# A message once per chunk, kept in a ring, and the last 24 sums of a first graph layer in float32

### What is the reference?

```python
h = jnp.maximum(_layernorm(x, axis=-1), 0.0)          # x: (3125, 256)
ei = jnp.concatenate([h[src], edge_attr], axis=-1)    # edge_attr: (50000, 64)
core = jnp.maximum(ei @ W1 + b1, 0.0) @ W2 + b2
gate = jax.nn.sigmoid(ei @ Wg + bg)
msg = gate * core
agg = jax.ops.segment_sum(msg, dst, num_segments=h.shape[0])
out = agg + h                                         # then a layer norm, and the second layer
```

### Which lines change?

The stages that make a message (edge inputs, inner activation, gate, core, message) run once per chunk, 196 times, in the order of the chunks. The message goes into slot `c % 32` of a ring of 32 slots. The stages that sum run once per block, 220 times; a block reads its message from the ring, at a slot number `slot_i` that ScalarE, VectorE and (for the last 24) TensorE load into a register. Block b's sum stands in the pipeline where it stood, so the last 24 sums come after the last chunk. For those the high and low parts are not formed: VectorE makes a float32 one-hot `hot_late` by comparison, and TensorE multiplies it with the float32 message in the ring. SyncE, ScalarE, VectorE and TensorE run the edge phase as straight code in place of loops; GpSimd keeps its loop, over 196 chunks. Setup tiles share their memory with the ring, so VectorE waits for two earlier stores ahead of the phase. The setup has four more small products and one more copy, for gather indices by chunk (`src_chunk`).

```diff
+MSGS = 32
+LATE = WINDOWS - 1
...
-        chunk_i = sb(ctx, "chunk_i", [1, BLOCKS], i32)
+        slot_i = sb(ctx, "slot_i", [1, BLOCKS], i32)
...
-            msg = sb(l0, "msg", [P, 2, 2 * HID], f32)
+            hot_late = sb(l0, "hot_late", [P, 2, 2, P], f32)
+            msg = sb(l0, "msg", [P, MSGS, 2 * HID], f32)
...
+        def chunks_and_blocks(engine, stages):
+            for u in range(max(count + lag for _, lag, count in stages)):
+                for stage, lag, count in stages:
+                    if 0 <= u - lag < count:
+                        stage(u - lag)
...
-            def load_edges(k, q):
-                b = SLOTS * k + q
-                after(sp, ea_lo_done, b - SLOTS + 1)
-                c = sp.value_load(chunk_i[0:1, ds(b, 1)], min_val=0, max_val=CHUNKS - 1)
+            def load_edges(c):
+                slot = c % SLOTS
+                after(sp, ea_lo_done, c - SLOTS + 1)
...
-                    g.tensor_copy(idx[:, half, :, :], src_col[:, ds(b, SLOTS), :]).then_inc(idx_done, 1)
+                    g.tensor_copy(idx[:, half, :, :], src_chunk[:, ds(b, SLOTS), :]).then_inc(idx_done, 1)
...
-            with pool.Fori(0, (BLOCKS - SLOTS) // (2 * SLOTS)) as k:
+            with pool.Fori(0, (CHUNKS - SLOTS) // (2 * SLOTS)) as k:
...
-            def high_message(k, q):
-                b = SLOTS * k + q
+            def high_message(b):
+                m = act.value_load(slot_i[0:1, ds(b, 1)], min_val=0, max_val=MSGS - 1)
                 act.wait_ge(msg_done, b + 1)
                 after(act, sum_ready, b - 1)
-                s.copy(msg_hi[:, q % 2, :, :].rearrange("p i f -> p (i f)"), msg[:, q % 2, :]).then_inc(msg_hi_done, 1)
+                s.copy(msg_hi[:, b % 2, :, :].rearrange("p i f -> p (i f)"), msg[:, ds(m, 1), :].rearrange("p o f -> p (o f)")).then_inc(msg_hi_done, 1)
...
-            pipeline(act, [(split_edges, 0), (one_hot, 4), (distances, 3), (relu_inner, 2), (high_message, 4), (gates, 3)], BLOCKS, SLOTS)
+            chunks_and_blocks(act, [(split_edges, 0, CHUNKS), (one_hot, 4, CHUNKS), (distances, 3, CHUNKS), (relu_inner, 2, CHUNKS),
+                                    (high_message, 4, CHUNKS), (gates, 3, CHUNKS)])
...
-                after(dve, msg_lo_done, b - 1)
-                v.tensor_tensor(msg[:, q % 2, :], bank[4 + q % 2][:], gate[:, q % 2, :], ALU.mult).then_inc(msg_done, 1)
+                after(dve, msg_lo_done, c - MSGS + LATE + 1)
+                v.tensor_tensor(msg[:, c % MSGS, :], bank[4 + c % 2][:], gate[:, c % 2, :], ALU.mult).then_inc(msg_done, 1)
...
+            def low_message(b):
+                if b >= CHUNKS:
+                    for i in range(2):
+                        last = v.tensor_scalar(hot_late[:, b % 2, i, :], iota_node[:], rel_col[:, b, i:i + 1], None, ALU.is_equal)
+                    last.then_inc(hot_late_done, 1)
+                    return
+                m = dve.value_load(slot_i[0:1, ds(b, 1)], min_val=0, max_val=MSGS - 1)
                 dve.wait_ge(msg_hi_done, b + 1)
-                v.tensor_tensor(msg_lo[:, q % 2, :, :].rearrange("p i f -> p (i f)"), msg[:, q % 2, :],
-                                msg_hi[:, q % 2, :, :].rearrange("p i f -> p (i f)"), ALU.subtract).then_inc(msg_lo_done, 1)
+                v.tensor_tensor(msg_lo[:, b % 2, :, :].rearrange("p i f -> p (i f)"), msg[:, ds(m, 1), :].rearrange("p o f -> p (o f)"),
+                                msg_hi[:, b % 2, :, :].rearrange("p i f -> p (i f)"), ALU.subtract).then_inc(msg_lo_done, 1)
...
-            pipeline(dve, [(message, 3), (low_relu, 2), (add_gate, 2), (low_edges, 0), (low_message, 3), (add_sums, 4)],
-                     BLOCKS, SLOTS)
+            dve.wait_ge(steps_out, 2 * HEADS * 16)
+            dve.wait_ge(row_out, 32)
+            chunks_and_blocks(dve, [(message, 3, CHUNKS), (low_relu, 2, CHUNKS), (add_gate, 2, CHUNKS), (low_edges, 0, CHUNKS),
+                                    (low_message, 3, BLOCKS), (add_sums, 4, BLOCKS)])
...
+            def sum_messages(b):
+                if b >= CHUNKS:
+                    m = pe.value_load(slot_i[0:1, b:b + 1], min_val=0, max_val=MSGS - 1)
+                    pe.wait_ge(msg_done, CHUNKS)
+                    pe.wait_ge(hot_late_done, b - CHUNKS + 1)
+                    for i in range(2):
+                        last = mm(bank[6 + b % 2][:, 0:HID], hot_late[:, b % 2, i, :],
+                                  msg[:, ds(m, 1), i * HID:(i + 1) * HID].rearrange("p o f -> p (o f)"), i == 0, i == 1)
+                    last.then_inc(sum_ready, 1)
+                    return
...
-            pipeline(pe, [(edge_inputs, 0), (sum_messages, 3), (core, 1)], BLOCKS, SLOTS)
+            chunks_and_blocks(pe, [(edge_inputs, 0, CHUNKS), (sum_messages, 3, BLOCKS), (core, 1, CHUNKS)])
```

More of the change, by code:

```diff
@@ L37 @@
 BROWS = 4
+MSGS = 32
+LATE = WINDOWS - 1
 FIRST_COL = HEADS * BATCH - 2
 FAR_APART = 2.0 ** 100
-assert CHUNKS % 2 == 0 and BLOCKS % SLOTS == 0 and BLOCKS % KEEP == 0 and KEEP % BROWS == 0
+assert CHUNKS % (2 * SLOTS) == SLOTS and MSGS % SLOTS == 0 and MSGS > LATE + 4 and BLOCKS % KEEP == 0 and KEEP % BROWS == 0
 def build(nc, x, src, dst, etype, ea, w1, wg, b_cat, w2, b2, ln0, query_col, wqkv, b_qkv, rel, wo, b_o, ln1, out):
@@ L95, in build @@
             gath = sb(l0, "gath", [P, SLOTS, 2, 2 * HID], f32)
[L96 to L102, removed]
             w_edge_hi = sb(l0, "w_edge_hi", [P, 2 * HID], f32r)
             w_edge_lo = sb(l0, "w_edge_lo", [P, 2 * HID], f32r)
-            w2_sb = sb(l0, "w2_sb", [P, 2, HID], f32)
             w2_hi = sb(l0, "w2_hi", [P, 2, HID], f32r)
             w2_lo = sb(l0, "w2_lo", [P, 2, HID], f32r)
-            b_cat_sb = sb(l0, "b_cat_sb", [P, 2 * HID], f32)
-            b2_sb = sb(l0, "b2_sb", [2 * SHARES, HID], f32)
             b2_parts = sb(l0, "b2_parts", [2 * SHARES, HID], f32r)
-            node_row = sb(l0, "node_row", [P, 2, 2 * HID], f32)
             ea_in = sb(l0, "ea_in", [P, SLOTS, CHUNK], f32)
@@ L122, in build @@
             hot = sb(l0, "hot", [P, 2, 2, P], f32r)
-            nat_i = sb(l0, "nat_i", [HALF_C, 3, 2, CHUNK], i32)
-            nat_f = sb(l0, "nat_f", [HALF_C, 3, 2, CHUNK], f32)
+            hot_late = sb(l0, "hot_late", [P, 2, 2, P], f32)
             ends_i = sb(l0, "ends_i", [HALF_C, 3, 2], i32)
@@ L130, in build @@
             last_b = sb(l0, "last_b", [HALF_C, 2], f32)
-            iota_b = sb(l0, "iota_b", [HALF_C, BLOCKS], f32)
-            upto = sb(l0, "upto", [HALF_C, HALF_C], f32)
+            src_chunk = sb(l0, "src_chunk", [P, CHUNKS, 2], i32)
             ones_c = sb(l0, "ones_c", [P, CHUNK], f32)
-            passed = sb(l0, "passed", [HALF_C, 2, BLOCKS], f32)
-            chosen = sb(l0, "chosen", [HALF_C, 2, BLOCKS], f32)
             win_f = sb(l0, "win_f", [1, BLOCKS], f32)
             neg_off = sb(l0, "neg_off", [1, BLOCKS], f32)
-            row_b = sb(l0, "row_b", [HALF_B, 2, 2, 2, CHUNK], bf16)
+            pro = ExitStack()
+            with pro:
+                dst_row = sb(pro, "dst_row", [HALF_B, 2, CHUNK], f32)
+                far_row = sb(pro, "far_row", [HALF_B, 2, CHUNK], f32)
+                step_row = sb(pro, "step_row", [HALF_B, 2, CHUNK + 1], f32)
+                w_node = sb(pro, "w_node", [P, 2, 2 * HID], f32)
+                w_node_hi = sb(pro, "w_node_hi", [P, 2, 2 * HID], f32r)
+                w_node_lo = sb(pro, "w_node_lo", [P, 2, 2 * HID], f32r)
+                w_edge = sb(pro, "w_edge", [P, 2 * HID], f32)
+                w2_sb = sb(pro, "w2_sb", [P, 2, HID], f32)
+                b_cat_sb = sb(pro, "b_cat_sb", [P, 2 * HID], f32)
+                node_row = sb(pro, "node_row", [P, 2, 2 * HID], f32)
+                nat_i = sb(pro, "nat_i", [HALF_C, 3, 2, CHUNK], i32)
+                nat_f = sb(pro, "nat_f", [HALF_C, 3, 2, CHUNK], f32)
+                passed = sb(pro, "passed", [HALF_C, 2, BLOCKS], f32)
+                chosen = sb(pro, "chosen", [HALF_C, 2, BLOCKS], f32)
+                row_b = sb(pro, "row_b", [HALF_B, 2, 2, 2, CHUNK], bf16)
+                iota_b = sb(pro, "iota_b", [HALF_C, BLOCKS], f32)
+                upto = sb(pro, "upto", [HALF_C, HALF_C], f32)
+                b2_sb = sb(pro, "b2_sb", [2 * SHARES, HID], f32)
+            msg = sb(l0, "msg", [P, MSGS, 2 * HID], f32)
         l1 = ExitStack()
@@ L239, in build @@
                              "sum_ready", "sum_added"))
+        hot_late_done = sem("hot_late_done")
         beta_added, beta1_added, n1_done, scaled_done, x1_done = (
@@ L344, in _ @@
             pipeline(sp, [(store_rows, 0)], WPAD, 2)
-            def load_edges(k, q):
-                b = SLOTS * k + q
-                after(sp, ea_lo_done, b - SLOTS + 1)
-                c = sp.value_load(chunk_i[0:1, ds(b, 1)], min_val=0, max_val=CHUNKS - 1)
+            def load_edges(c):
+                slot = c % SLOTS
+                after(sp, ea_lo_done, c - SLOTS + 1)
                 chunk = ea[ds(c, 1), :, :].rearrange("o d e -> (o d) e")
```

(134 more changed lines are left out.)

### What does the profiler show before the change?

One profiled execution on the slowest core, in us unless ns is written; L12 is line 12 of the kernel. 1 busy time (PEld: TensorE's weight loads), 2 busy tenths in 40 slices (PEclk: granted clock), 3 DMA queues, 4 the chain that ended last, 5 costly groups with the idle time before them and its releaser, 6 DMA issues. The chain is left out here.

```text
span 1895.1 us, 46044 instructions
## 1 busy us (share of the span) xinstructions
PE 1660.5 (88%) x11647; PEld 1543.2 (81%) x11647; DVE 1617.6 (85%) x3652; ACT 1047.8 (55%) x2325; POOL 1040.0 (55%) x1079
## 2 busy tenths in 40 slices
PE   6979999999999999996096999889899899899844
PEld 3779999999999999996085888788788788788633
DVE  5569999999999999999874799888888788888887
ACT  1468888888888888885453444343343343343114
POOL 0056666666566666665714766565565565565164
PEclk6989999999999999998598999999999999999978
DMA  4466666666666666662227877576576576676513
GB/s 130 153 188 186 185 188 185 185 186 184 188 185 185 186 183 188 184 186 85 98 97 248 251 205 213 169 208 185 170 208 179 170 207 181 178 200 190 195 51 102
DMA packets 165698, 333.74 MB, mean 176 GB/s; under 512 B 31015, under 2 KB 101384, under 8 KB 165092
## 3 DMA queue, kind: packets, MB, share of 16 engines
q0 software_dynamic: 70400, 231.64, 42.6%
q1 hardware_dynamic: 95204, 101.16, 16.9%
HBM read 307.63 MB, written 25.06 MB: 176 GB/s over the span
## 5 line engine op out<-in xcount | busy, mean ns | idle before, releaser
L456 POOL DMA_INDIRECT gath<-edge_in_tab,idx x440 | 464.2, 1055 | 301.3 <-DVE gate_in L864 230.5
L469 POOL DMA_INDIRECT kept_more<-kv_tab,idx x176 | 173.4, 985 | 145.4 <-DVE weighted L1029 87.1
L1128 PE MATMUL bank<-w_lo,relu_hi 128*128 128x256 f32 x880 | 249.4, 283 | 0.0
L1128 PE MATMUL bank<-w_hi,relu_lo 128*128 128x256 f32 x880 | 249.3, 283 | 0.0
L1128 PE MATMUL bank<-w_hi,relu_hi 128*128 128x256 f32 x880 | 249.3, 283 | 0.0
L1128 PE MATMUL bank<-weighted,hot 128*128 128x260 f32 x880 | 238.7, 396 | 4.4 <-DVE agg L1060 4.4
L606 ACT ACTIVATE relu_hi<-bank 128x512 fp32r<-128x512 f32 x220 | 131.7, 599 | 141.6 <-PE bank L1128 141.6
L1128 PEld LDWEIGHTS bank<-weighted,hot 128*128 128x128 f32 x880 | 172.4, 197 | 34.5 <-DVE hot L1038 6.3
L1131 PE MATMUL bank<-ident,gath 128*128 128x128 f32 x880 | 168.8, 274 | 23.9 <-DVE ea_parts L851 13.3
L469 POOL DMA_INDIRECT hs<-kv_tab,idx x132 | 141.9, 1075 | 80.5 <-DVE weighted L1029 47.9
L873 DVE TENSOR_TENSOR msg<-bank,gate 128x512 f32<-128x512 f32 x220 | 152.1, 692 | 33.3 <-PE bank L1128 17.2
(11 more groups left out here) (266 smaller groups left out, 5018.9 us busy)
## 6 DMA issues: line engine op xcount, KB each, us to landing
ea_in<-in_ea SPq DMA_DIRECT2D x440, 64.0 KB
block_row<-row_tab SPq DMA_DIRECT2D x440, 64.0 KB
gath<-edge_in_tab,idx POOLq DMA_INDIRECT x440
kv_tab<-qkv_row SPq DMA_DIRECT2D x26, 258.0 KB, 2.5
edge_in_tab<-node_row SPq DMA_DIRECT2D x26, 256.0 KB, 2.0
xs<-in_x SPq DMA_DIRECT2D x1, 3328.0 KB, 15.5
rows_tab<-xs SPq DMA_DIRECT2D x1, 3328.0 KB, 9.3
rows_tab<-hs SPq DMA_DIRECT2D x1, 3328.0 KB, 10.9
```

Source lines behind the costliest of these rows:

```text
L456: g.indirect_dma_start(gath[:, q, i, :], None, edge_in_tab, bass.IndirectOffsetOnAxis(ap=idx[:, half, q, i:i + 1], axis=0)).then_inc(gath_ ...
L469: g.indirect_dma_start(kept(u, 0, KVW)[:, i, :], None, kv_tab, bass.IndirectOffsetOnAxis(ap=idx1[:, half, u % BATCH, i:i + 1], axis=0)).th ...
L1128: return nc.tensor.matmul(out_, lhsT=lhs, rhs=rhs, start=start, stop=stop)
```

### How fast was the old version?

| what | value |
|---|---|
| time, median of 3 executions | 1894.05 us (1893.74 to 1898.3) |
| the profiled execution, its own time | 1896.89 us |
| its span in the profile | 1895.1 us |
| PE, PEld, DVE busy | 1660.5, 1543.2, 1617.6 us |
| ACT, POOL busy | 1047.8, 1040.0 us |
| share of the DMA engines in the edge phase (500 to 700 us) | 0.64 |
| instruction queue q14 | 74 packets, 0.61 MB |
| instruction queue q8 | 20 packets, 0.33 MB |

### What was expected?

TensorE was taken to bound the edge phase. 1894 us less 85 for removed messages, plus 31 for late sums and 1 for setup, gave 1841 us, 8 times in 10 between 1824 and 1862.

### Did it help?

Faster: a run takes 3.6% less time than it did.

The changed kernel took 1826.55 us (median of 4 executions, 1823.15 to 1830.16) beside 1894.81 us for the kernel before on the same chip: a ratio of 0.9637, 95% interval 0.9612 to 0.9662. It is faster by 3.6%. The prediction was 1841 us, with 1824 to 1862 as its range.

The account below looks back on a forecast made before the run.

Parts of the forecast that it names:

- The message work of 24 blocks: Edge phase: removing message work of 24 of 220 blocks, all on TensorE's path at 3.53 us each, saves 84.7 us.
- The 24 late sums: End of edge phase: 24 sums come back at 1.3 us each, some register loads in the open, adding 31 us.
- a ring of dependences: Late sums: add, one-hot, sum, add two blocks on; one turn takes 2.3 us for two blocks, 1.2 us a block.
- The other 196 steps: Edge phase: the remaining steps keep their 30 matmuls and so their 3.53 us each.
- 1 us had been put down for the setup: Setup: its extra products and copy add an estimated 1 us.
- The rival: Edge phase: TensorE or VectorE waits 0.3 us per chunk, 59 us back, ending at 1900 us; chance of slower 0.05.
- TensorE's stall: End of gathers: TensorE's 13.34 us idle stays, as GpSimd's add still starts after the last gather.
- The step that failed: Whole kernel: the sum from 1894 us had terms only for messages, late sums and setup, none for the second layer.

### Why was the prediction right, and what it missed?

**The main cause.** The kernel is faster because 24 of 220 blocks no longer make a message in a phase that TensorE bounds. The edge phase went from 785.33 to 732.41 us, 52.9 of the 67.0 us between the two profiled executions, and no part of that comes from the straight code: with straight code alone it took 786.62 us. Another 14.3 us come from a loop of the second layer that the change does not touch.

**The message work of 24 blocks was priced at TensorE's period, 3.53 us a block, 84.7 us in all.** Right as far as the sum shows. The price came from 1700 matmuls in 200 us with TensorE never idle, and 30 matmuls a block. No run takes this work away by itself; the 52.9 us that were gained, the 28.5 us of the late sums and the 3.5 us of slower steps (both below) add up to 84.9 us.

**The 24 late sums were priced at 1.2 us by a ring of dependences (add, one-hot, sum) and taken at 1.3 us, 31 us.** The size was right, and the first figure was the better one. They took 28.45 us, 1.19 us each. One-hot 0.47 us, add 0.42 us and 0.32 to 0.38 us of waiting for TensorE make up a block on VectorE. That the ring sets the pace is not shown: TensorE too is recorded as busy for 18.24 of 19 us there. With the high and low parts put back for these sums alone they took 44.7 us, 1.86 us each, and the kernel 1846.01 us.

**The other 196 steps were to keep their time.** Nearly. They lost 0.02 us each, 3.5 us by block 180, and the first sum came 1.4 us later where 1 us had been put down for the setup. Of 84.7 - 28.5 = 56.2 us the edge phase kept 52.9 us.

**The rival: the written-out programs starve an engine, 59 us back.** It did not come. The loaded code went from 0.94 to 2.03 MB, yet TensorE had 1701 matmuls in 200 us with straight code alone.

**TensorE's stall while VectorE's subtract stands beside GpSimd's long add was to stay.** Right, 12.84 us of idle TensorE against 13.34 us.

**The step that failed: the sum let everything outside the edge phase keep its time.** The block loop of the second layer, with the same instructions, took 719.20 us in place of 733.47 us, and these 14.3 us are nearly all of the 14.5 us between the predicted 1841 us and the measured 1826.55 us. The cause is where VectorE's code for that loop lies. Putting 98 empty instructions at the start of VectorE's program made the unchanged kernel's loop 717.17 us long and the kernel 1.25% faster (ratio 0.9875). With 158 of them in the changed kernel its loop went back to 733.38 us and the kernel to 1842.27 us, close to the 1841 us of the prediction.

How the place acts can be followed in the traces. In a bad place VectorE waits 0.45 us twice per 20 blocks in the loop's body, once of it just ahead of the loop's turn, and somewhat longer at the turn: 3.66 us on average over eight turns against 3.38 us. TensorE is idle through the turn, 29.4 us over the eight turns before the change and 24.3 us after it. After some turns its granted clock is 0.50 (1.2 GHz) and four matmuls take 2.07 us in place of 1.13 us. In the kernel before that happened at or right behind all eight turns, in the changed kernel at five. Ten blocks with such a turn take 38.0 us on average in the changed kernel, and with the clock kept 35.4 us. So a turn that keeps the clock is worth 2.6 us, of which 0.4 us is shorter idle time of TensorE.

The profiles of the other four kernels bear this out. Where the loop took 717 to 719 us (the kernel before with straight code alone, the same kernel with 98 empty instructions, the changed kernel with the late sums by parts) the clock stayed at three, three and four of the eight turns, with 23.8 to 24.1 us of idle TensorE; where it took 733.38 us, at none, with 29.0 us. Each of these counts is from one execution. The length of the idle time alone did not sort the turns: one of 2.88 us in the changed kernel lost the clock, and one of 3.40 us in the changed kernel with the late sums by parts kept it. Why a given place is good or bad stays open.

So the time was forecast within its range because the change's own part was sized well: 54 us were forecast for the edge phase and 52.9 us measured. That the unforeseen 14.3 us still left the total inside the range, 2.5 us from its lower end, is owed to the width of the range and not to anything the prediction knew. The same change made at equal place of the code moves the edge phase by 52 to 53 us (785.33 to 732.05 us, and 784.79 to 732.41 us). The whole kernel is then less than 3.6% faster: 2.8% with both in the bad place (1842.27 us against 1897.81 us, ratio 0.9719), and an estimated 2.4% with both in the good one (0.9637 / 0.9875 = 0.976).

### What carries over to other kernels?

Where one engine has no idle time in a stretch, price a removed piece by that engine's period, and price what comes back by the slowest turn of the engines that depend on each other. The net of the two was forecast here at 54 us and measured at 52.9 us; the part that came back, at 31 us and 28.45 us.

A change that alters the length of a program ahead of a hardware loop also moves the loop's code, and that alone was worth 0.8 to 1.3% here in either direction, up to a third of what the whole change measured. Before crediting or blaming an edit, compare the stretches that it does not touch, and if they moved, run the kernel before with a padding of empty instructions.

At a loop's turn look at what the starved engine does next. In the four profiles in which the turns left TensorE idle for 3.0 us on average, it kept 2.4 GHz after three or four of eight turns; in the two with 3.6 and 3.7 us, after none.

### What did the runs show of the hardware that was not expected?

- Ninety-eight empty instructions made a kernel faster by 1.25%, 1874.21 us beside 1897.81 us, and 158 made another slower, 1842.27 us against 1826.55 us. They cost nothing where they stood, ahead of a wait for data: the first sum of the edge phase came at 117.60 us with them and at 118.79 us without.
- A hardware loop of 20 blocks waits 3 to 4 us at each turn on VectorE, with no releaser in the profile. Straight code of twice the loaded volume (2.03 MB against 0.94 MB) showed no such wait at TensorE while the DMA engines were 0.65 busy. The Trainium skill, page "Vector Engine (DVE) Microarchitecture Reference", section "1.2 Instruction fetch and dispatch (NX sequencer)", says that an instruction is 64 bytes. By it a packet of the queue q14 (0.61 MB over 74 packets, 8.2 KB) would be an estimated 128 instructions. No run here shows the piece in which code is loaded.
